# The output projection's bias: from a TensorE product in the last stage to a GpSimd addition in the layers

**Trace summary.** How to read it: one execution, slowest core, us unless ns; L and a number is a source line. 1 busy time by engine, 2 the same in 40 slices (tenths; PEclk the granted TensorE clock), 3 DMA queues, 4 the chain that set the end, 5 groups by cost and what they waited for, 6 DMA issues and landing times. The chain is left out here.

```text
span 3902.5 us, 62397 instructions
## 1 busy us (share of the span) xinstructions
PE 3590.5 (92%) x15695; PEld 2278.2 (58%) x15695; DVE 3268.1 (84%) x4490; ACT 2105.5 (54%) x4287; POOL 2351.6 (60%) x2882
## 2 busy tenths in 40 slices
PE   6878999999999999569999999999999999999698
PEld 5655565565565555335555555555555555566586
DVE  7745777777777677689999999999999999999597
ACT  3215676666666666544445554554555445445564
POOL 6713323323323323178888888888888888776563
PEclk9989999999999999889999999999999999999899
DMA  5511334334334334420011110111111111200884
GB/s 160 155 46 45 83 66 82 83 66 82 83 66 81 83 66 80 90 102 24 24 46 32 34 41 19 46 32 43 32 32 38 26 43 32 42 0 0 270 286 157
DMA packets 647541, 275.10 MB, mean 70 GB/s; under 512 B 544929, under 2 KB 585506, under 8 KB 647458
## 3 DMA queue, kind: packets, MB, share of 16 engines
q1 hardware_dynamic: 620162, 251.37, 24.9%
q10 hardware_dynamic: 23200, 18.61, 1.8%
q0 software_dynamic: 4096, 4.20, 0.6%
HBM read 137.80 MB, written 136.31 MB: 70 GB/s over the span
## 5 line engine op out<-in xcount | busy, mean ns | idle before, releaser
L1476 ACT ACTIVATE scan_S<-scan_S,scan_alpha 128x256 f32<-128x256 f32 x2048 | 788.4, 448 | 847.2 <-DVE scan_Sq L1559 533.8
L1349 POOL TENSOR_TENSOR scan_uk<-scan_u,scan_qk 128x512 f32<-128x512 f32 x1024 | 1105.6, 1101 | 79.1 <-POOL scan_u L1339 69.7
L1706 PE MATMUL scan_S<-scan_uk,scan_ident 128*128 128x512 f32 x2048 | 1026.0, 616 | 53.2 <-ACT scan_S L1476 32.2
L1718 PE MATMUL scan_p_o<-scan_Sq,scan_ident 128*128 128x256 f32 x4096 | 967.0, 379 | 0.0
L1718 PEld LDWEIGHTS scan_p_o<-scan_Sq,scan_ident 128*128 128x128 f32 x4096 | 778.5, 190 | 322.8 <-issue 243.1
L1549 DVE TENSOR_TENSOR scan_Sk<-scan_S,scan_qk 128x1024 f32<-128x1024 f32 x512 | 626.2, 1223 | 31.1 <-PE scan_S L1706 30.1
L1553 DVE TENSOR_REDUCE scan_r<-scan_Sk 128x64 f32<-128x1024 f32 x512 | 626.9, 1224 | 17.6
L1559 DVE TENSOR_TENSOR scan_Sq<-scan_S,scan_qk 128x1024 f32<-128x1024 f32 x512 | 621.1, 1213 | 2.0 <-PE scan_S L1706 1.9
L1706 PEld LDWEIGHTS scan_S<-scan_uk,scan_ident 128*128 128x128 f32 x2048 | 343.6, 189 | 473.2 <-POOL scan_uk L1349 364.2
L1029 PE MATMUL lay_p_y<-lay_w,lay_hid 128*128 128x256 f32 x2048 | 457.2, 381 | 33.1 <-ACT lay_hid L944 31.3
L1029 PEld LDWEIGHTS lay_p_y<-lay_w,lay_hid 128*128 128x128 f32 x2048 | 384.1, 190 | 98.4 <-issue 48.7
(11 more groups left out here) (221 smaller groups left out, 4456.1 us busy)
## 6 DMA issues: line engine op xcount, KB each, us to landing
scratch_qkv<-lay_conv_out SPq DMA_DIRECT2D x378, 128.0 KB, 3.4
scan_qk<-scratch_qkv SPq DMA_DIRECT2D x128, 256.0 KB, 2.7
scratch_residual<-emb_x SPq DMA_DIRECT2D x64, 256.0 KB, 2.1
lay_res<-scratch_residual ACTq DMA_DIRECT2D x32, 512.0 KB, 4.2
scratch_hidden<-lay_h SPq DMA_DIRECT2D x32, 512.0 KB, 3.7
scratch_gate<-lay_gate SPq DMA_DIRECT2D x32, 512.0 KB, 4.7
scan_v<-scratch_qkv SPq DMA_DIRECT2D x64, 256.0 KB, 3.6
fin_o<-scratch_o SPq DMA_DIRECT2D x64, 256.0 KB, 3.8
```

Of the source, the lines that this page charges most:

```text
L1349: nc.gpsimd.tensor_tensor(uk[x][:, gs], us, over_d(1, slot, at, t), ALU.mult).then_inc(uk_ready[x], 1)
L1476: last = nc.scalar.activation(S[x][:, g], S[x][:, g], ACT.Copy, scale=alpha[:, x * GC + g, bass.ds(n, 1)])
L1706: last = nc.tensor.matmul(S[x][:, bank * 2:bank * 2 + 2].rearrange("p g e d -> p (g e d)"), ident[:], uk[x][:, bank * 2:bank * 2 + 2].rear ...
L1718: last = nc.tensor.matmul(p_o[slot][:, 0:2 * G * DH], ident[:], Sq[:, slot, e].rearrange("p t g d -> p (t g d)"), start=(e == 0), stop=(e ...
```

**Timings so far.**

| | before |
|---|---|
| profiled execution | 3904.24 us, span 3902.5 us |
| TensorE busy, whole span | 3590.5 us (92%) |
| VectorE / ScalarE / GpSimd busy | 3268.1 / 2105.5 / 2351.6 us |
| layers, 900 to 1050 us: TensorE, GpSimd busy | 141.54, 43.23 of 150 us |
| scan, 3500 to 3600 us: TensorE, VectorE busy | 98.48, 98.82 of 100 us |
| `finish`, each 20 us from 3680 to 3860 us: TensorE busy | 20.00 of 20 us |
| `finish`, 3860 to 3880 us: TensorE busy | 14.65 of 20 us |
| bias products of `project` (L1943, `fin_p_o`) | 64 rows, 24.5 us busy |

**Computes.**

```python
h = tok(x)                                   # [64, 256, 256]; ends with layernorm(..., ln2_g, ln2_b)
h = h + attn(layernorm(h))                   # attn ends: out_gate * y @ Wo + bo
h = h + ffn(layernorm(h))                    # x_int = clip(round(x / scale)); (x_int * scale) @ w.T + bias
```

**Patch.**

`bo` becomes a sixth row beside the layer-norm rows. After `h` is ready GpSimd adds that row to it, into a new tile `h_out` of two slots; the store to DRAM takes `h_out`. `h` itself, without the bias, goes on to the normalisation as before. `h`'s slot is free once `h_out` is made, and `h_out`'s once it is stored. In `finish` the bias product of `project` is gone and the first product of each block opens the bank. The split of the two bias rows into three BF16 parts, done by GpSimd during the scan, keeps the feed-forward bias alone.

```diff
-        rows = s.sb("rows", [P, 5, D])
+        rows = s.sb("rows", [P, 6, D])
...
+        h_out = s.sb("h_out", [P, SLOTS, NT, D])
...
-                    sp.wait_ge(h_ready, done(i))
-                    sp.dma_start(d["hidden"][bass.ds(i, 1)].rearrange("a p c n -> p (a c) n"), h[:, slot])\
+                    sp.wait_ge(h_out_ready, done(i))
+                    sp.dma_start(d["hidden"][bass.ds(i, 1)].rearrange("a p c n -> p (a c) n"), h_out[:, slot])\
                         .then_inc(h_stored[slot], 16)
...
                     nc.gpsimd.tensor_tensor(h[:, slot], h[:, slot], row(4), ALU.add).then_inc(h_ready, 1)
+
+                    pool.wait_ge(h_ready, done(i))
+                    pool.wait_ge(h_stored[slot], (i - slot) * (16 // SLOTS) + 16)
+                    nc.gpsimd.tensor_tensor(h_out[:, slot], h[:, slot], row(5), ALU.add).then_inc(h_out_ready, 1)
...
                     dve.wait_ge(normed[1], done(i))
-                    dve.wait_ge(h_stored[slot], (i - slot) * (16 // SLOTS) + 16)
+                    dve.wait_ge(h_out_ready, done(i - SLOTS))
                     dve.wait_ge(normed[2], done(i - SLOTS))
...
-                        later(nc.gpsimd.tensor_tensor(rows[:, D:2 * D], rows[:, D:2 * D], qs[:, 2:3].broadcast_to([P, D]), ALU.mult))
+                        later(nc.gpsimd.tensor_tensor(rows, rows, qs[:, 2:3].broadcast_to([P, D]), ALU.mult))
...
-                        later(nc.gpsimd.tensor_copy(late.row_parts[at:at + 1], row_part[at:at + 1].rearrange("p (k n) -> p k n", k=2)))
+                        later(nc.gpsimd.tensor_copy(late.row_parts[at:at + 1], row_part[at:at + 1]))
...
-                        later(nc.gpsimd.tensor_copy(rest, row_part))
+                        later(nc.gpsimd.tensor_copy(rest[:, 0:D], row_part))
...
-                        later(nc.gpsimd.tensor_tensor(rows, rows, rest, ALU.subtract))
+                        later(nc.gpsimd.tensor_tensor(rows, rows, rest[:, 0:D], ALU.subtract))
...
                         to = p_o[slot % 2 * 2 + bb]
-                        bias(to, 0)
                         for j in (bb * 2, bb * 2 + 1):
                             for hf in range(H2):
                                 last = nc.tensor.matmul(to[:, (j % 2) * D:(j % 2 + 1) * D], o[:, slot, hf, j * P:(j + 1) * P], wo[:, hf],
-                                                        start=False, stop=(hf == H2 - 1), skip_group_check=True)
+                                                        start=(hf == 0), stop=(hf == H2 - 1))
```

More of the change, by code:

```diff
@@ L135, in __init__ @@
         self.parts = take(3 * H2 * D // 2, BF16).rearrange("p (k c n) -> p k c n", k=3, c=H2)
-        self.row_parts = take(D, BF16).rearrange("p (k n) -> p k n", k=2)
+        self.row_parts = take(D // 2, BF16)
         self.wo = take(H2 * D).rearrange("p (c n) -> p c n", c=H2)
@@ L620, in layers @@
         up_done, gelu_done, down_done, x4_ready = s.sem("up_done"), s.sem("gelu_done"), s.sem("down_done"), s.sem("x4_ready")
-        h_scaled, h_ready = s.sem("h_scaled"), s.sem("h_ready")
+        h_scaled, h_ready, h_out_ready = s.sem("h_scaled"), s.sem("h_ready"), s.sem("h_out_ready")
         h_stored = s.sems("h_stored")
@@ L678, in _ @@
             def _(pool):
-                for sm in (mix_copied, x3_ready, x3b_ready, h_ready):
+                for sm in (mix_copied, x3_ready, x3b_ready, h_ready, h_out_ready):
                     pool.sem_inc(sm, HEAD_START)
@@ L1131, in delta_scan @@
         rest = stage[:, 2 * H2 * D:3 * H2 * D]
-        rows = stage[:, 3 * H2 * D:3 * H2 * D + 2 * D]
+        rows = stage[:, 3 * H2 * D:3 * H2 * D + D]
         folds = squares[:].rearrange("p k e t -> p (k e t)")
-        row_part = folds[:, 0:D].bitcast(BF16)
+        row_part = folds[:, 0:D // 2].bitcast(BF16)
         spread = folds[:, D:D + H2 * P + BG]
@@ L1269, in _ @@
                 sp.dma_start(tern.rearrange("p (c n) -> p c n", c=H2), d["ternary"].rearrange("(c p) n -> p c n", p=P)).then_inc(late_loaded, 16)
-                sp.dma_start(rows.rearrange("p (k n) -> p k n", k=2), d["rows2"]).then_inc(late_loaded, 16)
+                sp.dma_start(rows, d["ffn_bias"]).then_inc(late_loaded, 16)
                 sp.dma_start(late.wo, d["wo"].rearrange("(c p) n -> p c n", p=P)).then_inc(late_loaded, 16)
@@ L1940, in _, with bias @@
                     pe.sem_inc(sm, HEAD_START)
-                def bias(to, n):
-                    nc.tensor.matmul(to[:, :], ones, row_parts[:, n:n + 1].broadcast_to([P, 2, D]), start=True, stop=False,
+                def bias(to):
+                    nc.tensor.matmul(to[:, :], ones, row_parts.rearrange("p (k n) -> p k n", k=1).broadcast_to([P, 2, D]), start=True, stop=False,
                                      skip_group_check=True)
@@ L1973, in multiply @@
                     for bb in range(2):
-                        bias(p_f[bb], 1)
+                        bias(p_f[bb])
                         for j in (bb * 2, bb * 2 + 1):
@@ L2029, in layout @@
     out |= {
-        "rows": np.broadcast_to(np.stack([tok["ln1_g"], tok["ln1_b"], tok["mlp_b2"], tok["ln2_g"], tok["ln2_b"]]),
-                                (P, 5, D)).copy(),
+        "rows": np.broadcast_to(np.stack([tok["ln1_g"], tok["ln1_b"], tok["mlp_b2"], tok["ln2_g"], tok["ln2_b"], attn["bo"]]),
+                                (P, 6, D)).copy(),
         "cols": np.concatenate([by_partition(tok["mlp_b1"])] + [by_partition(attn[k]) for k in ("bq", "bk", "bv", "bg")]
@@ L2049, in layout @@
         "wo": attn["Wo"],
-        "rows2": np.broadcast_to(np.stack([attn["bo"], ffn["bias"]]), (P, 2, D)).copy(),
+        "ffn_bias": np.broadcast_to(ffn["bias"], (P, D)).copy(),
         "ternary": np.ascontiguousarray(ffn["ternary_weight"].T),
```

**After the run.** About level: a run takes 0.24% less time than it did.

The changed kernel takes 3898.43 us (median of 9 runs, 3893.52 to 3901.86) against 3908.0 us before (median of 9, 3906.98 to 3911.19): ratio 0.9976, 95% interval 0.9968 to 0.9985. The medians differ by 9.6 us; by the ratio it is 9.4 us less, of 5.9 to 12.5 us by the interval.

What follows compares the result with a forecast made beforehand. The prediction took TensorE to pace the last stage, then VectorE after the change. It gave 10 us for 25 shorter turns, 1 us for the scan's split and none for the layers: 3896 us, range 3892 to 3902.

Steps and rivals of the forecast that it cites:

- the distance from a bias product's start to the next product's: Last stage: each product removed saves TensorE 0.22 us, so a turn loses 0.44 us and could shrink to 6.94 us.
- VectorE, close behind, takes over: Last stage: VectorE has 6.96 us of its own per turn and sets the pace; the turn ends near 6.97 us.
- 25 full turns of TensorE x 0.41 = 10 us: Last stage, 3680 to about 3860 us: some 25 turns gain 0.41 us each, 10 us; filling turns give little.
- GpSimd's gap: Layers: the new 2.35 us addition fits between 936.31 and 939.38 us, ending about 938.75; layers unchanged.
- The forecast's way to a slower kernel: Layers: addition and VectorE's statistics hold each other up, 32 x 2.35 = 75 us, about 3971 us; chance of slower 0.04.
- 1 us for the split of the bias row: Scan: GpSimd's split of the bias row handles half the elements; 1 us allowed.
- A busy share of 0.89: Last stage: DMA share rises from 0.84 to 0.89, still short of full.

Runs made afterwards that it cites:

- the four experiments: In order: bias products gone without the addition, 0.9975; addition with products kept, 1.0003; no last-stage bias product, 0.9974; one VectorE operation of 0.69 us less, 0.9968.

**Why the prediction was right.**

**The main cause.** The gain comes from the two bias products that each turn of the last stage no longer has. TensorE set the pace there at 7.38 us a turn; without them its turn is 6.95 us, that is 2 x 0.215 us less, and the stage took 246.9 us in place of 257.9 in the profiled executions. With the products taken out and no addition put into the layers the kernel took 3897.02 us (ratio 0.9975); with the addition put in and the products kept it took 3906.77 us (1.0003). The change has both and took 3898.43 us (0.9976, interval 0.9968 to 0.9985).

**What one product costs.** The prediction took 0.22 us, the distance from a bias product's start to the next product's, and not the 0.38 us of its own row. The turn fell by 0.43 us, which bears it out; at 0.38 us each it would have fallen by 0.76. The Trainium skill, page "TensorE: Matmul & The Clock Gate", section "Back-to-back issue gap", gives an isolated product of 512 columns a gap of N / 2.4 + 2.5 ns, that is 216 ns. The 0.43 us for two agree, at a granted clock of 1.00. For a stream of weight loads and products, which this is, the same section gives 131 ns, by which, as an estimate, the turn would have fallen by 0.26 us. The measurement decides against that figure here.

**Who sets the pace afterwards.** The prediction said that VectorE, close behind, takes over at 6.96 us and the turn ends near 6.97. The direction was right, and the size 0.08 us off: VectorE's own turn is 6.88 us. The prediction had taken the wait of 0.42 us from the turn of 7.38; but without a wait VectorE's output starts 0.08 us before the operation ahead of it ends, so the wait cost 0.50 us. The trace of before already showed it, in four turns of 6.87 us without a wait. TensorE's turn is 6.95 us, so after the change the two are within 0.07 us of each other; that the forecast turn of 6.97 lies so near TensorE's is chance, as it was read off VectorE. With two more products taken out, those of the feed-forward bias, the turn was 6.88 us, TensorE waited 0.20 us a turn for VectorE, and the kernel took 3895.57 us (ratio 0.9974). With one operation of 0.69 us taken from VectorE's turn instead it was 6.96 us, VectorE waited 0.59 us for TensorE, and the kernel took 3892.64 us (0.9968). Neither alone can make a full turn much shorter now.

**How the terms add up.** The prediction counted 25 full turns of TensorE x 0.41 = 10 us. From projection to projection there are 25, before of 7.38 us, 184.5 in all, and after 174.5: 23 of 6.95, one of 7.06, and one of 7.63, in which TensorE waits 0.51 us for VectorE to empty a bank. That is 10.0 us of the stage's 11.0; the last one lies where the pipeline fills and empties. So the count was right, the gain of a turn 0.43 and not 0.41, and a loss of 0.8 us in two turns was not foreseen: that the sum comes out so well is in part luck.

VectorE, whose output ends the stage, shows the same 10.0 us. It begins some 2 us behind TensorE, after one operation that took 2.88 us in place of 0.69 in both kernels (the last section). Before, it caught up in four turns of 6.87 us and then waited, for 20 turns of 7.38 us. After, it gains only 0.07 us a turn, has 25 turns of 6.88 us (one of 7.19) and does not wait for TensorE until the projections end: 20 x (7.38 - 6.88) = 10.0 us.

**The addition in the layers.** The prediction put it into GpSimd's gap, to end before VectorE's statistics do. It starts at 937.28 and ends at 939.63 us, 0.54 us before the next norm on GpSimd, which starts 5.41 us after the addition that makes `h`, against 5.42 before. In three of the 32 turns, the first and the last two, the gap is shorter and the norm comes 0.3 us later than before. From first to last addition the layers took 1297.4 to 1298.8 us in four kernels that have it and 1297.1 and 1297.7 us in two that don't, 41.8 to 41.9 us a turn. The forecast's way to a slower kernel, all 75 us of the additions on the turns, is excluded; a cost below 1 us is not.

**The microsecond in the scan.** The prediction allowed 1 us for the split of the bias row, which has half the elements now. This small step failed: it gives nothing. GpSimd's copies there fell from 610 to 398 ns, yet around them VectorE's steps follow each other after 3.53, 3.53, 3.53 and 3.86 us in both kernels; these operations lie in time that GpSimd had to spare (from 3420 to 3500 us it idles 13.9 us before and 17.0 after, waiting for VectorE).

**DMA.** A busy share of 0.89 was predicted for the DMA engines and 0.92 measured (305 GB/s). It does not limit: the turn stayed at VectorE's and TensorE's own lengths.

**What to carry to other kernels.**

A small operation on the engine that sets the pace is priced by the distance between starts, not by its row's length, and is worth that much only until the next engine is full: look up the second engine's own turn first, best in turns where it waits for nothing, since the idle time of a wait leaves out the overlap that the wait costs. Work that is moved to another engine is free where that engine waits in every turn for something that ends later anyway; one timeline of one turn shows it. When two engines are tied, a further cut on either one alone brings almost nothing per turn.

**What the runs showed of the hardware.**

**VectorE held up beside GpSimd.** Some of VectorE's operations take far longer beside a long GpSimd operation. In the last stage each of the six kernels shows it at least once; this is the changed kernel:

```profile
3692.86 2.36 POOL L1839 TENSOR_TENSOR fin_o<-fin_o,fin_gate 128x1024 f32<-128x1024 f32 x1
3692.89 2.88 DVE L1894 TENSOR_TENSOR fin_xq<-fin_clipped,fin_same 128x1024 bf16<-128x1024 bf16 x1
```

VectorE's product `fin_xq` takes 2.88 us where it takes 0.69 in the other turns, and ends at 3695.77, 0.55 us after GpSimd's. In the kernel before it takes 2.88 us too, so it is no cost of the change. It is how VectorE comes to begin its full turns some 2 us behind TensorE.

The new addition does the same on a small scale. Where the layers drain it runs beside another VectorE operation than it does in a full turn. Timelines before, and then after the change:

```profile
1607.37 0.45 DVE L824 TENSOR_SCALAR lay_taps<-lay_pre,halves_cols 128x512 f32<-128x512 f32 x1
1607.67 0.20 POOL L693 TENSOR_SCALAR lay_vare<-lay_mv 128x4 f32<-128x4 f32 x1 [2.19 <-DVE lay_mv L755]
```

```profile
1606.66 2.34 POOL L730 TENSOR_TENSOR lay_h_out<-lay_h,lay_rows 128x1024 f32<-128x1024 f32 x1
...
1608.47 0.81 DVE L829 TENSOR_SCALAR lay_taps<-lay_pre,halves_cols 128x512 f32<-128x512 f32 x1
1609.08 0.25 POOL L694 TENSOR_SCALAR lay_vare<-lay_mv 128x4 f32<-128x4 f32 x1
```

The tap's multiplication (`lay_taps`) took 0.81 us beside the addition and 0.45 without it. In the last two turns of the layers it was 0.81 to 0.83 us in every kernel with the addition and 0.45 or 0.46 in the two without. The statistics (1.41 us for four) ran beside the addition at their old speed.

The norm behind the addition starts 4.85 us after the addition that makes `h` began, against 4.54 us. That is another effect: it has to wait for the new addition on its own engine, which ends at 1609.00 us.

The Trainium skill, page "GPSIMD Engine Reference", section "Key points", says that GpSimd shares its interfaces to SBUF, the on-chip memory, with VectorE, with contention for VectorE instructions in a two-port mode or with two inputs from SBUF. The product `fin_xq`, which reads two tiles, agrees with it; the tap's multiplication reads one, and no row shows in which mode it ran.

**The scan varies by itself.** Between its first and last VectorE product the six profiled executions took 1913.9, 1917.3, 1915.4, 1914.2, 1914.2 and 1911.8 us (before, after, and the four experiments in order), without any order by what was changed. Among what differs is TensorE's granted clock where the scan starts, as busy times by stretch show (PE, PEld, DVE, ACT, POOL, clock, DMA share, GB/s), before and then after:

```profile
1690.00:1750.00 60.00, 49.71 (x148) 27.38 (x148) 50.77 (x47) 23.16 (x60) 49.41 (x62) 0.96 0.08 27
```

```profile
1690.00:1750.00 60.00, 50.08 (x142) 27.61 (x141) 50.05 (x44) 22.57 (x60) 49.82 (x59) 0.89 0.08 27
```

The clock is a mean over stretches at its lower level, 0.50 (1.2 GHz), and its full one (2.4 GHz); TensorE had been busy for 9.4 and 7.9 of the 50 us ahead of it (1640 to 1690 us). That the clock makes the difference is not shown. A difference of 5 us between two single executions of this kernel therefore says little; the lengths of the stages and the turns do.
